# A graph-attention pass over edges: value rows weighed by VectorE in one instruction, its hand-overs spread over one more turn

## The chip, the cores and the metric

The kernel runs on one core of a Trainium2 chip. The metric is the device time of one execution in microseconds (us). Five engines work side by side and hand work to each other through semaphores: TensorE (PE, its weight loads PEld), VectorE (DVE), ScalarE (ACT), GpSimd (POOL) and SyncE (SP).

## The reference

One attention layer over a graph with 12,500 nodes and 212,500 edges (two heads of 64 channels), a layer norm, two graph convolutions and another layer norm. The change lies in the attention layer:

```python
q = q_all[dst].reshape(-1, HEADS, CH)
k = k_all[src].reshape(-1, HEADS, CH)
v = v_all[src].reshape(-1, HEADS, CH)
e = (edge_attr @ We).reshape(-1, HEADS, CH)
k = k + e
alpha = jnp.sum(q * k, axis=-1) / math.sqrt(CH)
m = jax.ops.segment_max(alpha, dst, num_segments=N)
ex = jnp.exp(alpha - m[dst])
denom = jax.ops.segment_sum(ex, dst, num_segments=N)
a = ex / (denom[dst] + 1e-16)
out_e = (v + e) * a[:, :, None]
out = jax.ops.segment_sum(out_e.reshape(-1, HEADS * CH), dst, num_segments=N)
```

## The kernel before

The kernel runs stages one after the other: node tables, a first pass over the edges, the second pass (`attention`), then node stages and two convolutions. The first pass leaves one row of 256 floats (key plus edge term, value plus edge term) for each edge in the table `kvtab2` in memory, and sorts the edges by destination. Only the second pass is touched.

The second pass goes through the sorted edges in 440 turns (`QUADS`) of 512 edges: four tiles of 128 edges, one edge in a partition. Nodes are grouped in buckets of 128; each tile belongs to one bucket. For its 512 edges q a turn needs, in this order:

- ScalarE `take` copies the four row numbers of each partition; GpSimd issues four gathers of 128 rows (`a_g`), eight buffers deep; VectorE `one_hot` writes the edge-to-node matrices (`a_hot`).
- TensorE `turn_hot` transposes the one-hots, ScalarE `turned_hot` copies them out (`a_hotT`), TensorE `query` multiplies them with the query rows of the bucket (`a_psQ`), VectorE `products` and `scores` give the scores.
- TensorE `turn_scores` lays the scores out along the free axis (`a_psS`), ScalarE `turned_scores` writes a reversed copy beside them, VectorE `maxima` runs a segmented maximum in both directions (`a_best`, one scan), ScalarE `turned_maxima` copies the reversed half (`a_fore`), TensorE `turn_back` brings both back to the edges (`a_psM`).
- VectorE `differences` and `lesser` give the score less its maximum (`a_dd`), ScalarE `weights` takes the exponential into the last column of each head in `a_wv` and forms the factor by which an earlier sum of the same node fades, and then, in eight copies of 128 x 64, multiplies each head's value row by its weight.
- TensorE `sum_up` adds the edges of a node by a product with the one-hots (`a_psA`), ScalarE `alphas` copies the fading factors, VectorE `add` brings the sums to `acc` in five instructions.

No scheduler is at work: each engine has a hand-written `body(q, r, k)` which says which turn's piece it does at which place. Before the change a turn's pieces are spread over three hand-overs: in step q VectorE scores turn q, scans turn q-1, takes the differences of q-2 and adds q-3; ScalarE weighs q-2; TensorE sums q-2 up, then turns q-1 back. The first eight and the last steps are written out, the rest is a hardware loop of eight steps. Every engine does its queue in order, so an instruction that waits holds back everything behind it. The two buffers of `a_wv`, `a_psA`, `a_dd` and `a_best` bind a turn to the one two before it; `a_psT`, `a_psQ`, `a_psS` and `a_psM` are single.

Of the kernel before, what the change touches and what calls it, by code (L numbers as in the profile page):

```python
# [22 lines left out]
P = 128  # L23
# [878 lines left out]
def attention(nc, st, a, c, q_all, acc, kvtab2, btab, order, breaks, breaks_back):  # L902
# [41 lines left out]
    fade_cut, fade_ready = sem("fade_cut"), sem("fade_ready")  # L944
    ex_ready, wv_ready, sum_ready, alpha_ready, added = sem("ex_ready"), sem("wv_ready"), sem("sum_ready"), sem("alpha_ready"), sem("added")
    block = st.enter_context(nc.Block())

    TOTAL = QUADS + 3
    EIGHTS = (QUADS - 14) // 8

    def steps(eng, body):
# [54 lines left out]
    def _(act):  # L1006
# [61 lines left out]
    def _(pe):  # L1068
# [36 lines left out]
            nc.tensor.matmul(fade_slot, f[:, 0:1], minus[:], start=False, stop=True).then_inc(m_ready, 1)  # L1105

        def sum_up(q, r):
            pe.wait_ge(wv_ready, q + 1)
            if is_loop(q) or q >= 2:
                pe.wait_ge(added, 5 * q - 4)  # L1110
            for j in range(4):
                n = VW if j == 0 else HEADS * HW
                m = nc.tensor.matmul(sums(r, j), hot[r][:, j, :], wv[r % 2][:, j, 0:n], start=True, stop=True)  # L1113
            m.then_inc(sum_ready, 1)

        def body(q, r, k):
# [4 lines left out]
            if live(q - 2):
                sum_up(q - 2, (r - 2) % 8)
            if live(q - 1):
                turn_back(q - 1, (r - 1) % 8)
# [10 lines left out]
    def _(dve):  # L1135
# [33 lines left out]
        def lesser(q, r):  # L1169
            dve.wait_ge(gap_ready, q + 1)  # L1170
            nc.vector.tensor_tensor(dd[r % 2][:], dd[r % 2][:], gap[:], ALU.min).then_inc(dd_ready, 1)

        def buckets(q):
            _, bs = nc.values_load_multi_w_load_instructions(brow[0:1, bass.ds(4 * q, 4)], engines=[mybir.EngineType.DVE],
                                                             min_val=0, max_val=NB - 1, skip_runtime_bounds_check_because="the table is clamped to the last bucket")
# [13 lines left out]
            m.then_inc(added, 1)  # L1189

        def body(q, r, k):
            p, old = (r - 1) % 8, (r - 3) % 8
            if live(q - 3):
                bs = buckets(q - 3)
# [12 lines left out]
            if live(q - 3):
                add(q - 3, old, bs, 2)
            if live(q - 1):
                maxima(q - 1, p, (q - 1) // 2 if isinstance(q, int) else 4 * k + (r - 1) // 2)  # L1210
            if live(q - 3):
                add(q - 3, old, bs, 3)
# [524 lines left out]
```

## Time and profile before

| | |
|---|---|
| Median of 3 runs | 10346.58 us (10345.83 to 10365.82) |
| Profiled execution, its own time | 10356.51 us |
| Its span, first to last instruction | 10354.6 us |
| Second pass, first to last scan | 2384.7 to 5385.5 us |
| Mean granted clock over the span | 0.665 |

The span is the time that the trace covers; the execution's own time is 1.9 us longer. Busy times are sums over instructions; a turn's length is read from the starts of the same instruction in successive turns.

### The profile page before, as it was taken

To read this page: it belongs to the slowest core of one execution; us is meant where nothing else is said; L and a number is where in the kernel's file an instruction comes from. 1 tells how busy PE (TensorE), PEld (TensorE's weight loads), DVE (VectorE), ACT (ScalarE), POOL (GpSimd) and SP (SyncE) were. 2 spreads that over 40 slices of the span, in tenths; PEclk is the share of its full clock that TensorE was granted. 3 is DMA by queue.
4 is the path that set the end of the run, shared out by engine and by line. 5 is a ranking of instruction groups with operands and counts; after the bars stand their busy time and mean duration, and the time that the engine had idled before them with its cause. 6 is when DMAs were issued, how large, how long until landed. Compare 5 with 4: busy or idle time off the path is not lost. (4 is left out here: it accounts for less than half of the span.)

```text
span 10354.6 us, 150516 instructions
## 1 busy us (share of the span) xinstructions
PE 5312.5 (51%) x31508; PEld 4556.5 (44%) x31509; DVE 7033.8 (68%) x23201; ACT 3456.5 (33%) x10808; POOL 6854.6 (66%) x6988
## 2 busy tenths in 40 slices
PE   4444444446666666666667444444446444444442
PEld 4444434445555555555555333333334333333331
DVE  4877787776766666666666666666664666666666
ACT  1344334435666666666654111111112000000001
POOL 3777777775555565556642777777773777777773
PEclk8666666667988889888887555555557555555555
DMA  6777877773222222222241222222223222222224
GB/s 158 218 232 230 237 233 230 231 221 91 78 78 78 78 79 78 78 78 78 78 78 40 53 53 53 53 53 53 53 53 43 53 53 53 53 53 53 53 53 49
DMA packets 848530, 1013.74 MB, mean 98 GB/s; under 512 B 389818, under 2 KB 680214, under 8 KB 847865
## 3 DMA queue, kind: packets, MB, share of 16 engines
q0 software_dynamic: 276992, 682.58, 26.2%
q1 hardware_dynamic: 514633, 321.44, 10.5%
q10 hardware_dynamic: 56752, 7.85, 0.5%
q8 instruction: 75, 1.23, 0.1%
q14 instruction: 78, 0.64, 0.0%
HBM read 757.74 MB, written 253.64 MB: 98 GB/s over the span
## 5 line engine op out<-in xcount | busy, mean ns | idle before, releaser
L1621 POOL DMA_INDIRECT c_g<-ltab,c_rec x3520 | 3340.8, 949 | 1156.2 <-issue 993.7
L1654 PE MATMUL c_psA<-c_g,c_hot 128*128 128x128 f32 x7040 | 1823.0, 441 | 2666.5 <-DVE c_hot L1699 2666.5
L1654 PEld LDWEIGHTS c_psA<-c_g,c_hot 128*128 128x128 f32 x7040 | 1567.5, 328 | 2921.6 <-DVE acc L1696 2855.8
L1000 POOL DMA_INDIRECT a_g<-kvtab,a_row x1760 | 1799.6, 1022 | 1219.0 <-ACT a_row L1008 783.3
L539 POOL DMA_INDIRECT acc<-kvtab,ks x1664 | 1670.8, 1004 | 506.8 <-issue 500.4
L1674 DVE SCALAR_TENSOR_TENSOR c_junk<-iota,c_rec,regA 128x128 f32<-128x128 f32 x3520 | 1030.0, 348 | 1055.5 <-DMA c_g<-ltab,c_rec 1054.6
L1629 ACT COPY c_rec<-records 128x8 f32 (+1 forms) x880 | 173.0, 197 | 3970.4 <-DVE c_hot L1699 3959.4
L1696 DVE TENSOR_TENSOR acc<-acc,c_psA 128x128 f32 x3520 | 987.5, 281 | 534.3 <-issue 492.5
L1699 DVE TENSOR_SCALAR c_hot<-iota,c_rec,c_gate 128x128 f32<-128x128 f32 x3520 | 1214.6, 346 | 0.0
L1043 ACT ACTIVATE a_wv<-a_g,a_wv 128x64 f32<-128x64 f32 x3520 | 881.1, 332 | 0.0
L612 PE MATMUL e_psT<-ident,e_rec 128*96 128x128 f32 x1664 | 384.3, 392 | 950.7 <-ACT e_rec L562 936.7
L1161 DVE TENSOR_TENSOR_SCAN a_best<-a_cut,a_best,a_psS 34x512 f32<-34x512 f32 x440 | 559.7, 1272 | 372.1 <-ACT a_psS L1018 372.1
L1113 PE MATMUL a_psA<-a_wv,a_hot 128*128 128x132 f32 x3520 | 600.4, 322 | 281.3 <-ACT a_wv L1043 280.9
L612 PEld LDWEIGHTS e_psT<-ident,e_rec 128*96 128x96 f32 x1664 | 292.5, 185 | 982.3 <-ACT e_rec L562 957.2
L623 PE MATMUL e_psE<-e_we,e_eaT 96*128 96x128 f32 x3328 | 635.0, 353 | 141.0 <-ACT e_eaT L547 119.8
L1113 PEld LDWEIGHTS a_psA<-a_wv,a_hot 128*128 128x128 f32 x3520 | 507.5, 221 | 409.3 <-DVE acc L1188 390.4
L865 DVE TENSOR_TENSOR acc<-acc,e_psE 128x1024 f32<-128x1024 f32 x416 | 498.1, 1215 | 249.8 <-PE e_psE L623 249.2
L623 PEld LDWEIGHTS e_psE<-e_we,e_eaT 96*128 96x128 f32 x3328 | 574.9, 260 | 197.2 <-ACT e_eaT L547 171.2
L1090 PE MATMUL a_psS<-ident,a_score 128*2 128x128 f32 x1760 | 265.3, 273 | 650.3 <-DVE a_best L1161 650.3
L1082 PE MATMUL a_psQ<-regA,a_hotT 128*128 x3520 | 548.1, 307 | 1.5 <-DVE a_kk L1146 1.5
L1082 PEld LDWEIGHTS a_psQ<-regA,a_hotT 128*128 128x128 f32 x3520 | 510.3, 223 | 1.9 <-issue 1.9
L1014 ACT COPY a_hotT<-a_psT 128x512 f32<-128x512 f32 x440 | 257.7, 586 | 702.7 <-PE a_psT L1073 699.7
(226 smaller groups left out, 9142.7 us busy)
## 6 DMA issues: line engine op xcount, KB each, us to landing
kvtab<-acc SPq DMA_DIRECT2D x416, 512.0 KB
c_g<-ltab,c_rec POOLq DMA_INDIRECT x3520
e_rec<-in_edge_attr SPq DMA_DIRECT2D x103, 512.0 KB
a_g<-kvtab,a_row POOLq DMA_INDIRECT x1760
acc<-kvtab,ks POOLq DMA_INDIRECT x1664
ltab<-s_trow SPq DMA_DIRECT2D x28, 451.5 KB
kvtab<-n_kv SPq DMA_DIRECT2D x14, 899.5 KB, 4.7
a_cut<-breaks SPq DMA_DIRECT2D x440, 4.0 KB
```

The lines of the kernel that those rows point to most:

```text
L539: nc.gpsimd.indirect_dma_start(out=ring[:, b % 3, j, :], out_offset=None, in_=kvtab, in_offset=bass.IndirectOffsetOnAxis(ks[:, at:at + 1]. ...
L612: m = nc.tensor.transpose(psT[n % 2][0:ATT, j * P:(j + 1) * P], rec[b % 2][:, 4 * q + j, :], c["ident"][:])
L623: m = nc.tensor.matmul(psE[n % 2][:, j * D:(j + 1) * D], eaT[n % 2][:, j * P:(j + 1) * P], we[:], start=True, stop=True)
L1000: nc.gpsimd.indirect_dma_start(out=g[r][:, j, :], out_offset=None, in_=kvtab2, in_offset=bass.IndirectOffsetOnAxis(row[r][:, j:j + 1].bitc ...
L1043: m = nc.scalar.activation(w[:, j, at:at + CH], g[r][:, j, D + h * CH:D + (h + 1) * CH], ACT.Copy, scale=w[:, j, at + CH:at + HW])
L1082: m = nc.tensor.matmul(psQ[:, j * D:(j + 1) * D], hotT[r % 2][:, j * P:(j + 1) * P], q_all[:, bass.ds(bs[j], 1), :].rearrange("p o d -> p ...
L1113: m = nc.tensor.matmul(sums(r, j), hot[r][:, j, :], wv[r % 2][:, j, 0:n], start=True, stop=True)
L1621: nc.gpsimd.indirect_dma_start(out=g[r][:, j, :], out_offset=None, in_=ltab, in_offset=bass.IndirectOffsetOnAxis(rec[r][:, j, 0:1].bitcast ...
L1654: m = nc.tensor.matmul(psA[r][:, j * D:(j + 1) * D], hot[r % 2][:, j, :], g[r][:, j, 0:D], start=True, stop=True)
L1674: m = nc.vector.scalar_tensor_tensor(junk[:, 4 * (r % 2) + j, :], c["iota"][:], rec[r][:, j, 1:2], s1, ALU.is_equal, ALU.mult, accum_out=z ...
L1696: nc.vector.tensor_tensor(at, at, psA[(r - 3) % 4][:, j * D:(j + 1) * D], ALU.add).then_inc(added, 1)
L1699: m = nc.vector.tensor_scalar(hot[p % 2][:, j, :], c["iota"][:], rec[p][:, j, 1:2], gate[p % 2][:, j:j + 1], ALU.is_equal, ALU.mult)
```

## The change

The pieces of a turn are spread over four hand-overs instead of three. In step q VectorE now adds turn q-4, weighs q-3, scans q-1 and takes the differences of q-2; ScalarE takes the exponentials of q-3; TensorE turns q-2 back before it lays out the scores of q, and sums up q-3. One step more is written out at the end (`QUADS + 4`). ScalarE's eight copies are gone: VectorE's new `weigh` multiplies all four tiles and both heads in one tensor_tensor with the weight column as a broadcast operand. ScalarE copies row numbers five turns ahead, where it was six.

```diff
-    TOTAL = QUADS + 3
+    TOTAL = QUADS + 4
...
-            nc.scalar.activation(w[0:1, 0, HEADS * HW:VW], faded[r % 2][:], ACT.Copy, bias=-1.0, scale=1.0)
-            for j in range(4):
-                for h in range(HEADS):
-                    at = h * HW
-                    m = nc.scalar.activation(w[:, j, at:at + CH], g[r][:, j, D + h * CH:D + (h + 1) * CH], ACT.Copy, scale=w[:, j, at + CH:at + HW])
-            m.then_inc(wv_ready, 1)
+            nc.scalar.activation(w[0:1, 0, HEADS * HW:VW], faded[r % 2][:], ACT.Copy, bias=-1.0, scale=1.0).then_inc(faded_ready, 1)
...
         def body(q, r, k):
-            if live(q - 3):
-                alphas(q - 3, (r - 3) % 8)
+            if live(q - 1):
+                turned_scores(q - 1, (r - 1) % 8)
+            if live(q - 4):
+                alphas(q - 4, (r - 4) % 8)
             if live(q + 2):
                 turned_hot(q + 2, (r + 2) % 8)
-            if live(q - 1):
-                turned_scores(q - 1, (r - 1) % 8)
-            if live(q - 2):
-                weights(q - 2, (r - 2) % 8)
+            if live(q - 3):
+                weights(q - 3, (r - 3) % 8)
             if live(q - 1):
                 turned_maxima(q - 1, (r - 1) % 8)
-            if live(q + 6):
-                take(q + 6, (r + 6) % 8)
+            if live(q + 5):
+                take(q + 5, (r + 5) % 8)
...
         def sum_up(q, r):
+            pe.wait_ge(faded_ready, q + 1)
             pe.wait_ge(wv_ready, q + 1)
...
+        def weigh(q, r):
+            w = wv[r % 2][:, :, 0:HEADS * HW].rearrange("p t (h w) -> p t h w", h=HEADS)
+            dve.wait_ge(ex_ready, q + 1)
+            used(dve, sum_ready, q - 1)
+            nc.vector.tensor_tensor(w[:, :, :, 0:CH], g[r][:, :, D:KE].rearrange("p t (h d) -> p t h d", h=HEADS),
+                                    w[:, :, :, CH].unsqueeze(3).broadcast_to([P, 4, HEADS, CH]), ALU.mult).then_inc(wv_ready, 1)
...
+            if live(q - 4):
+                dve.wait_ge(alpha_ready, q - 3)
+                add(q - 4, old, bs, 0)
+                add(q - 4, old, bs, 1)
             if live(q - 3):
-                dve.wait_ge(alpha_ready, q - 2)
-                add(q - 3, old, bs, 0)
+                weigh(q - 3, (r - 3) % 8)
+            if live(q - 1):
+                maxima(q - 1, p, (q - 1) // 2 if isinstance(q, int) else 4 * k + (r - 1) // 2)
+            if live(q - 4):
+                add(q - 4, old, bs, 2)
             if live(q - 2):
                 differences(q - 2, (r - 2) % 8)
-            if live(q - 3):
-                add(q - 3, old, bs, 1)
+            if live(q - 4):
+                add(q - 4, old, bs, 3)
             if live(q - 2):
                 lesser(q - 2, (r - 2) % 8)
```

What stands in the engines' queues in a step of the loop is shown at three places. ScalarE before, from the copy of the fading factors (`a_alpha`) of one step to the copy of the row numbers:

```order
L1027 ACTIVATE a_alpha<-a_psA 128x2
L1011 REGISTER_ALU
L1014 COPY a_hotT<-a_psT 128x512
L1018 COPY a_psS<-a_psS 2x512
L1033 ACTIVATE a_faded<-a_psM 1x2
L1034 ACTIVATE a_wv<-a_dd 128x4x2
L1036 ACTIVATE a_faded<-a_faded 1x2
L1039 ACTIVATE a_wv<-a_faded 1x2
L1043 ACTIVATE a_wv<-a_g,a_wv 128x64 x8
L1023 COPY a_fore<-a_best 2x512
L1008 ISA
L1008 COPY a_row<-order 128x4
```

ScalarE in the changed kernel, from the copy of the turned scores of one step to its row numbers:

```order
L1018 COPY a_psS<-a_psS 2x512
L1027 ACTIVATE a_alpha<-a_psA 128x2
L1014 COPY a_hotT<-a_psT 128x512
L1033 ACTIVATE a_faded<-a_psM 1x2
L1034 ACTIVATE a_wv<-a_dd 128x4x2
L1036 ACTIVATE a_faded<-a_faded 1x2
L1039 ACTIVATE a_wv<-a_faded 1x2
L1023 COPY a_fore<-a_best 2x512
L1008 ISA
L1008 COPY a_row<-order 128x4
```

The eight copies (`L1043 ... x8`) are gone, and the copy of the turned scores (`a_psS`) moved from behind the turned one-hots (`a_hotT`) to the head of the step. VectorE before, from the first add of a step (`acc<-acc,a_alpha,a_psA`) to the scan:

```order
L1184 SCALAR_TENSOR_TENSOR acc<-acc,a_alpha,a_psA 128x65
L1166 TENSOR_TENSOR a_dd<-a_score,a_psM 128x8
L1167 TENSOR_TENSOR a_gap<-a_score,a_psM 128x8
L1184 ISA
L1184 SCALAR_TENSOR_TENSOR acc<-acc,a_alpha,a_psA 128x65
L1171 TENSOR_TENSOR a_dd<-a_dd,a_gap 128x8
L1186 REGISTER_ALU
L1188 ISA
L1188 TENSOR_TENSOR acc<-acc,a_psA 128x130
L1159 TENSOR_TENSOR a_carry<-a_cut,a_best 2x1
L1161 SCALAR_TENSOR_TENSOR a_best<-a_cut,a_best,a_psS 34x512
```

VectorE in the changed kernel, from the first add of a step to the differences behind the scan:

```order
L1187 SCALAR_TENSOR_TENSOR acc<-acc,a_alpha,a_psA 128x65
L1187 ISA
L1187 SCALAR_TENSOR_TENSOR acc<-acc,a_alpha,a_psA 128x65
L1173 TENSOR_TENSOR a_wv<-a_g,a_wv 128x4x2x64
L1152 ISA
L1155 TENSOR_TENSOR a_carry<-a_cut,a_best 2x1
L1157 SCALAR_TENSOR_TENSOR a_best<-a_cut,a_best,a_psS 34x512
L1189 REGISTER_ALU
L1191 ISA
L1191 TENSOR_TENSOR acc<-acc,a_psA 128x130
L1162 TENSOR_TENSOR a_dd<-a_score,a_psM 128x8
L1163 TENSOR_TENSOR a_gap<-a_score,a_psM 128x8
```

The weighing (`a_wv<-a_g,a_wv`) stands new between the second add and the scan, and the differences (`a_dd`, `a_gap`) and one add moved from ahead of the scan to behind it. TensorE before, from the layout of the scores (`a_psS`) to the transposes of the one-hots (`a_psT`):

```order
L1090 MATMUL a_psS<-ident,a_score 2x128 x4
L1113 MATMUL a_psA<-a_wv,a_hot 128x132
L1113 MATMUL a_psA<-a_wv,a_hot 128x130 x3
L1099 MATMUL a_psM<-ident,a_best 128x2
L1101 MATMUL a_psM<-ident,a_best 128x2 x3
L1103 MATMUL a_psM<-ident,a_fore 128x2 x4
L1104 MATMUL a_psM<-ident,a_carry 1x2
L1105 MATMUL a_psM<-a_minus,a_fore 1x2
L1073 MATMUL a_psT<-ident,a_hot 128x128 x4
```

TensorE in the changed kernel, the same pieces:

```order
L1094 MATMUL a_psM<-ident,a_best 128x2
L1096 MATMUL a_psM<-ident,a_best 128x2 x3
L1098 MATMUL a_psM<-ident,a_fore 128x2 x4
L1099 MATMUL a_psM<-ident,a_carry 1x2
L1100 MATMUL a_psM<-a_minus,a_fore 1x2
L1085 MATMUL a_psS<-ident,a_score 2x128 x4
L1109 MATMUL a_psA<-a_wv,a_hot 128x132
L1109 MATMUL a_psA<-a_wv,a_hot 128x130 x3
L1068 MATMUL a_psT<-ident,a_hot 128x128 x4
```

The way back to the edges (`a_psM`) moved from behind the sums (`a_psA`) to ahead of the layout of the scores.

## Rows read from the trace of the kernel before

**Rows 1.** The page's busy time of each engine over the span.

```profile
PE 5312.5 (51%) x31508; PEld 4556.5 (44%) x31509; DVE 7033.8 (68%) x23201; ACT 3456.5 (33%) x10808; POOL 6854.6 (66%) x6988
```

**Rows 2.** The scan line alone: count, shortest, median, longest ns, first and last start.

```profile
L1161 DVE TENSOR_TENSOR_SCAN a_best<-a_cut,a_best,a_psS x440: 1261/1272/1273, 2384.7 to 5385.5; 34x512 f32<-34x512 f32 x147
```

**Rows 3.** Windows of the second pass: length, busy us (count), clock, DMA share, GB/s.

```profile
3200.00:4200.00 1000.00, 688.65 (x5415) 582.41 (x5413) 696.33 (x1904) 656.79 (x2495) 599.81 (x586) 0.90 0.27 78
```

**Rows 4.** Waits in 3000 to 4000 us: total us, times, longest.

```profile
POOL a_g L1000 <- ACT a_row L1008: 256.9, 141, 3.7
ACT a_hotT L1014 <- PE a_psT L1073: 226.6, 147, 2.4
...
PE a_psA L1113 <- ACT a_wv L1043: 92.2, 146, 0.7
```

**Rows 5.** Timeline of one turn: start, us, engine, line, work, idle before and its releaser.

```profile
3500.45 0.59 ACT L1014 COPY a_hotT<-a_psT 128x512 f32<-128x512 f32 x1 [1.32 <-PE a_psT L1073]
...
3500.65 0.14 DVE L1159 TENSOR_TENSOR a_carry<-a_cut,a_best 2x1 f32<-2x1 f32 x1
3500.94 0.57 ACT L1018 COPY a_psS<-a_psS 2x512 f32<-2x512 f32 x1
3501.45 0.15 ACT L1033 ACTIVATE a_faded<-a_psM 1x2 f32<-1x2 f32 x1
3501.51 0.20 ACT L1034 ACTIVATE a_wv<-a_dd 128x8 f32<-128x8 f32 x1
3501.54 1.27 DVE L1161 TENSOR_TENSOR_SCAN a_best<-a_cut,a_best,a_psS 34x512 f32<-34x512 f32 x1 [0.75 <-ACT a_psS L1018]
...
3502.04 2.00 ACT L1043 ACTIVATE a_wv<-a_g,a_wv 128x64 f32<-128x64 f32 x8
...
3502.96 0.60 PE L1090 MATMUL a_psS<-ident,a_score 128*2 128x128 f32 x4 [1.65 <-DVE a_best L1161]
...
3504.18 1.16 PE L1113 MATMUL a_psA<-a_wv,a_hot 128*128 128x132 f32 x8 [0.62 <-ACT a_wv L1043]
...
3505.27 0.38 PE L1099 MATMUL a_psM<-ident,a_best 2*128 2x2 f32 x2
...
3506.18 0.66 PE L1073 MATMUL a_psT<-ident,a_hot 128*128 128x128 f32 x4
...
3506.87 0.59 ACT L1014 COPY a_hotT<-a_psT 128x512 f32<-128x512 f32 x1 [1.32 <-PE a_psT L1073]
```

**Rows 6.** Windows of that turn and of a stretch in the next one.

```profile
3500.45:3506.87 6.42, 4.15 (x39) 3.47 (x38) 4.72 (x14) 4.48 (x18) 4.16 (x4) 1.00 0.28 83
...
3510.58:3515.20 4.62, 4.61 (x27) 4.33 (x28) 2.09 (x9) 0.88 (x3) 2.67 (x4) 0.50 0.22 64
```

**Rows 7.** Timeline, a turn later: the next copy of the turned one-hots.

```profile
3515.20 0.59 ACT L1014 COPY a_hotT<-a_psT 128x512 f32<-128x512 f32 x1 [2.30 <-PE a_psT L1073]
```

**Rows 8.** Line groups in 3000 to 4000 us: busy us, mean ns, idle before.

```profile
L1139 DVE TENSOR_TENSOR a_hot<-order,iota 128x512 f32<-128x512 f32 x146 | 98.9, 677 | 0.0
...
L1000 POOL DMA_INDIRECT a_g<-kvtab,a_row x586 | 599.3, 1023 | 400.6 <-ACT a_row L1008 256.9 <-issue 143.8
```

**Rows 9.** Timeline of the stage after: a two-input VectorE product of 896 elements.

```profile
5418.05 1.09 DVE L1548 TENSOR_TENSOR s_r<-s_r,s_sq 128x896 f32<-128x896 f32 x1
```

**Rows 10.** Timeline, GpSimd issuing gathers ahead of the first turns.

```profile
2363.68 0.95 POOL L1000 DMA_INDIRECT a_g<-kvtab,a_row  x1 [0.30 <-issue]
```

**Rows 11.** Timeline, GpSimd beside the one-hot of the turn in rows 5.

```profile
3502.92 0.68 DVE L1139 TENSOR_TENSOR a_hot<-order,iota 128x512 f32<-128x512 f32 x1
...
3503.09 1.33 POOL L1000 DMA_INDIRECT a_g<-kvtab,a_row  x1 [0.30 <-issue]
```

**Rows 12.** Timeline, second turn: scan, gather issue, one-hot.

```profile
2384.68 1.27 DVE L1161 TENSOR_TENSOR_SCAN a_best<-a_cut,a_best,a_psS 34x512 f32<-34x512 f32 x1 [1.32 <-ACT a_psS L1018]
2385.22 2.14 POOL L1000 DMA_INDIRECT a_g<-kvtab,a_row  x1 [0.30 <-issue]
2385.88 0.66 DVE L1139 TENSOR_TENSOR a_hot<-order,iota 128x512 f32<-128x512 f32 x1
```

More of the change, by code:

```diff
@@ L943, in attention @@
     score_back, scanned, fore_ready, m_ready, gap_ready, dd_ready = sem("score_back"), sem("scanned"), sem("fore_ready"), sem("m_ready"), sem("gap_ready"), sem("dd_ready")
-    fade_cut, fade_ready = sem("fade_cut"), sem("fade_ready")
+    fade_cut, fade_ready, faded_ready = sem("fade_cut"), sem("fade_ready"), sem("faded_ready")
     ex_ready, wv_ready, sum_ready, alpha_ready, added = sem("ex_ready"), sem("wv_ready"), sem("sum_ready"), sem("alpha_ready"), sem("added")
     block = st.enter_context(nc.Block())
-    TOTAL = QUADS + 3
+    TOTAL = QUADS + 4
     EIGHTS = (QUADS - 14) // 8
@@ L1038, in weights @@
             act.wait_ge(fade_ready, q + 1)
-            nc.scalar.activation(w[0:1, 0, HEADS * HW:VW], faded[r % 2][:], ACT.Copy, bias=-1.0, scale=1.0)
-            for j in range(4):
-                for h in range(HEADS):
-                    at = h * HW
-                    m = nc.scalar.activation(w[:, j, at:at + CH], g[r][:, j, D + h * CH:D + (h + 1) * CH], ACT.Copy, scale=w[:, j, at + CH:at + HW])
-            m.then_inc(wv_ready, 1)
+            nc.scalar.activation(w[0:1, 0, HEADS * HW:VW], faded[r % 2][:], ACT.Copy, bias=-1.0, scale=1.0).then_inc(faded_ready, 1)
         def body(q, r, k):
-            if live(q - 3):
-                alphas(q - 3, (r - 3) % 8)
+            if live(q - 1):
+                turned_scores(q - 1, (r - 1) % 8)
+            if live(q - 4):
+                alphas(q - 4, (r - 4) % 8)
             if live(q + 2):
                 turned_hot(q + 2, (r + 2) % 8)
-            if live(q - 1):
-                turned_scores(q - 1, (r - 1) % 8)
-            if live(q - 2):
-                weights(q - 2, (r - 2) % 8)
+            if live(q - 3):
+                weights(q - 3, (r - 3) % 8)
             if live(q - 1):
                 turned_maxima(q - 1, (r - 1) % 8)
-            if live(q + 6):
-                take(q + 6, (r + 6) % 8)
-        for q in range(6):
+            if live(q + 5):
+                take(q + 5, (r + 5) % 8)
+        for q in range(5):
             take(q, q)
@@ L1118, in body @@
                 query(q + 1, (r + 1) % 8)
+            if live(q - 2):
+                turn_back(q - 2, (r - 2) % 8)
             if live(q):
                 turn_scores(q, r)
[L1121 to L1124, printed above, removed]
+            if live(q - 3):
+                sum_up(q - 3, (r - 3) % 8)
             if live(q + 3):
@@ L1191, in body @@
         def body(q, r, k):
-            p, old = (r - 1) % 8, (r - 3) % 8
-            if live(q - 3):
-                bs = buckets(q - 3)
+            p, old = (r - 1) % 8, (r - 4) % 8
+            if live(q - 4):
+                bs = buckets(q - 4)
             if live(q):
@@ L1197, in body @@
                 scores(q, r)
+            if live(q - 4):
+                dve.wait_ge(alpha_ready, q - 3)
+                add(q - 4, old, bs, 0)
+                add(q - 4, old, bs, 1)
             if live(q - 3):
-                dve.wait_ge(alpha_ready, q - 2)
-                add(q - 3, old, bs, 0)
+                weigh(q - 3, (r - 3) % 8)
[3 more added lines that the diff above has]
+                add(q - 4, old, bs, 2)
             if live(q - 2):
                 differences(q - 2, (r - 2) % 8)
-            if live(q - 3):
-                add(q - 3, old, bs, 1)
+            if live(q - 4):
+                add(q - 4, old, bs, 3)
             if live(q - 2):
                 lesser(q - 2, (r - 2) % 8)
[L1207 to L1212, printed above, removed]
             if live(q + 3):
                 one_hot(q + 3, (r + 3) % 8)
-            if live(q - 3):
-                add(q - 3, old, bs, 4)
+            if live(q - 4):
+                add(q - 4, old, bs, 4)
         for w in wv:
```

## The prediction

> **What bounds the kernel now.** I read the page's busy times first: no engine is busy for 70% of the span (VectorE 68%, GpSimd 66%, TensorE 51%, ScalarE 33%) [rows 1], so what sets the pace has to be looked for stage by stage. The change touches the second pass alone. Its 440 scans start between 2384.7 and 5385.5 us [rows 2]: 3000.8 / 439 = 6.835 us for a turn. The window of 3200 to 4200 us shows no full engine there either: VectorE 696, TensorE 689, ScalarE 657 and GpSimd 600 us of 1000, at a mean granted clock of 0.90 [rows 3]. Engines that all idle a third of the time wait for each other, and the waits say in what shape: GpSimd for ScalarE's row numbers, ScalarE for TensorE's transposed one-hots, TensorE for ScalarE's weighed rows [rows 4]. The last two are one ring.
>
> The timeline of one turn gives that ring's length [rows 5]. From the copy of the turned one-hots at 3500.45 it is 0.49 to the copy of the turned scores, 0.51 to the Relu of the weights, 0.59 to the first of the eight value copies, 2.00 for these, 0.14 until TensorE begins to sum up, 1.09 until it begins the way back, 0.91 until it begins the transposes, and 0.69 until the next copy of turned one-hots at 3506.87. The sum is 6.42 us, the whole turn. TensorE has its work of a turn (4.15 us) and VectorE too (4.72) [rows 6]; they wait on the ring. The next turn takes 8.33 us (3506.87 to 3515.20) [rows 5, 7]; in it lies a stretch at a granted clock of 0.50, the lower level of 1.2 GHz, after full clock in the turn before [rows 6]. TensorE's part of the ring is longer there. With f such turns, 6.42 + 1.91 f = 6.835 gives f = 0.22, about one turn in five.
>
> **The change, part by part.** *The eight copies* leave ScalarE: 2.00 us out of the ring. The ring is also opened: ScalarE's weights of turn q-3 and TensorE's sums of q-3 no longer wait inside one step for the way back of q-1.
>
> *The weighing* is one tensor_tensor of 512 elements a partition on VectorE, both inputs in SBUF, one of them broadcast. No row shows it. The nearest is the one-hot, the same form and size: 677 ns [rows 8]; a longer two-input product of 896 elements took 1.09 us [rows 9]. I take 0.68, nearest by form and size; the bounds are 0.60 (it overlaps its neighbour a little) and 1.09.
>
> *What each engine then needs for a turn.* VectorE: 4.72 + 0.68 = 5.40 us [rows 6, 8], with bounds 5.32 and 5.81. TensorE: unchanged 4.15 at full clock. ScalarE: 4.48 - 2.00 = 2.48 [rows 5, 6].
>
> *The rings that stay.* The longest I find runs from scan to scan: scan end to the layout of scores 0.15 (3502.81 to 3502.96), layout 0.60, sums 1.09, transposes until ScalarE's copy 0.69, that copy until its next instruction 0.49, Relu to Exp 0.06, Exp 0.20, hand-over to VectorE 0.03 (as from 3501.51 to the scan at 3501.54), weighing 0.68, carry 0.14, scan 1.27 [rows 5, 8]. That is 5.40 us. The way back to the edges now has the time between two scans, together with the query products, so I cost its move at nothing; its cover is what VectorE does from the products to the end of the scan (weighing and scan alone are 0.68 + 1.27 = 1.95 us), and if that were gone the 0.91 us of [rows 5] would be added.
>
> *GpSimd* has the gathers. One issue takes 0.95 us and the next starts 0.30 later [rows 10]: four are 5.00 us. That is close to 5.40, and GpSimd does not run undisturbed. The issue at 3503.09, which starts while the one-hot runs, takes 1.33 instead of 0.95 [rows 11], and the mean of all issues of 3000 to 4000 us is 1023 ns, 0.08 above the undisturbed one [rows 8, 10]: 4 x 0.08 = 0.31 us a turn for one such VectorE instruction. Today this is hidden, since GpSimd waits for row numbers (256.9 us in those 147 turns, 1.75 a turn) [rows 4]. The weighing is a second instruction of that kind. I charge it the same 0.31, so GpSimd needs 5.00 + 0.31 + 0.31 = 5.62 us, more than VectorE and the ring. The bounds: nothing, if no issue starts under the weighing (5.31); and 2.14 - 0.94 = 1.20 us, which an issue lost where the one-hot stood queued directly behind a scan [rows 12] (6.51). I take 0.31, since in the loop no long instruction stands directly ahead of the weighing.
>
> The Trainium skill bears on this (GPSIMD Engine Reference, section 1, Specifications): GpSimd's SBUF interfaces are shared with VectorE, with contention for VectorE instructions that have two SBUF inputs. It speaks against the change, and the two rows of 3502.92 and 3503.09 agree with it: 1.33 against 0.95. If by that rule GpSimd stood still for the whole weighing, the sum would be 5.31 + 0.68 = 5.99 us a turn, an estimate, and some 9980 us; by the row it is 5.62.
>
> *The rest.* Row numbers are copied five turns ahead instead of six; five turns of 5.6 us cover an issue of 5 us amply. The extra wait of the sums (`faded_ready`) is for an instruction that follows the Exp and is over long before the weighing ends. The hand-over over four steps adds one step at the end, at most 5 us once.
>
> *The sum.* A turn of 5.62 us instead of 6.835 over 439 turns saves 533 us; less 5 is 528. Against the profiled execution's own 10356.5 us this gives 9828. That execution lies 10 us above the median of the runs shown (10346.6), so I forecast 9818 us. It assumes that the granted clock stays at 1.00: TensorE idles 6.42 - 4.15 = 2.27 us a turn now, and 1.47 then.
>
> **The rivals.** (B) *GpSimd loses nothing to the weighing*: VectorE and the ring set 5.40. For it: GpSimd pauses 0.30 of each 1.25 us, and part of the weighing falls there. Against it: the one-hot has the same pauses and costs 0.31. Time: 1.435 x 439 - 5 = 625 saved, 9722.
>
> (C) *The clock still falls in every fifth turn.* Then the ring pays 1.91 / 5 = 0.38 on top of 5.40 or 5.62, 5.78 to 6.00; at 5.90 it saves 405, 9941. For it: 0.90 now. Against it: TensorE idles less, and gathers made ahead in a long turn are not lost.
>
> (D) *The weighing costs GpSimd 1.20 us*, as it was in the second turn [rows 12]: 6.51 a turn, 138 saved, 10209. Against it: it needs a long instruction directly ahead of the weighing, and there stand two adds.
>
> (E) *Slower: GpSimd loses 1.20 us to both*, the weighing behind an add and the one-hot, which now stands directly behind `lesser`: 5.00 + 2.40 = 7.40 us a turn, 248 + 5 lost, 10600. It decides from a loss of 6.835 - 5.00 = 1.83 us a turn on. For it are only the two first turns of the pass, where the one-hot stood behind the scan.
>
> **How the numbers follow.** The forecast (a turn of 5.45 to 5.85; its own range 9743 to 9919) has 0.42, B 0.20, C 0.20, D 0.12, E 0.06. The time is the forecast's. The range reaches from a little under B, where VectorE's overlap gives 5.32 (9687), to the far end of C (6.00, 9985) and the near half of D, where the weighing costs 0.9 (6.2, 10070): 9680 to 10070, with E and most of D outside. No change and slower are told apart from faster at 0.2%, some 21 us, about what a measurement of this kernel can tell. All of A to D lie beyond it on the fast side: 0.93, with 0.01 for the edge of D, and 0.06 for E.
>
> **What would show it.** Scans 5.6 us apart; the weighing's group at 0.68 us; gather issues with a mean near 1.10 us (0.95 + 0.62 / 4), two of four lengthened; GpSimd's wait for row numbers nearly gone, and VectorE's products waiting for the gathers; ScalarE's copies gone, 2.5 us of work a turn; the clock at 1.00 in the windows of the pass. The sum is wrong if scans are 5.40 apart with GpSimd waiting (B), if every fifth is longer with the clock at 0.50 (C), or if issues of 2 us appear (D, E). A wait that I have overlooked would show as an engine's idle time under a releaser that is none of these, above all VectorE at the weighing for the Exp, or TensorE at the way back.

## The result, and the profile after

The changed kernel takes 9653.5 us (median of four runs, 9647.7 to 9661.4) against 10348.5 us for the kernel before in the same series: a ratio of 0.9326 (95% interval 0.9309 to 0.9342). That is faster, as forecast, but 165 us below the forecast of 9818 and 26 us below the low end of the range.

The scan line of the changed kernel, with the same columns as in [rows 2]:

```profile
L1157 DVE TENSOR_TENSOR_SCAN a_best<-a_cut,a_best,a_psS x440: 1260/1261/1264, 2388.7 to 4687.1; 34x512 f32<-34x512 f32 x147
```

(4687.1 - 2388.7) / 439 = 5.236 us for a turn, where it was 6.835. The difference of 1.599 us times 439 is 702 us. The profiled executions differ by 10356.5 - 9661.4 = 695; of the missing 7 us, 4.0 lie before the first scan (2388.7 against 2384.7) and 3.4 behind the last one, up to the end of the span. The whole gain is therefore in the length of a turn.

The window of 3200 to 4200 us [rows 3], and the page's busy times [rows 1]:

```profile
3200.00:4200.00 1000.00, 786.33 (x7150) 684.45 (x7149) 974.26 (x2706) 490.61 (x1740) 736.20 (x775) 0.98 0.35 103
```

```profile
PE 5034.0 (52%) x31508; PEld 4371.7 (45%) x31509; DVE 7164.4 (74%) x23641; ACT 2604.1 (27%) x7288; POOL 6735.4 (70%) x6988
```

VectorE is now busy for 974 us of 1000, where it was 696: the pass has one full engine. GpSimd's 736 us leave out the pauses between its issues. The clock is 0.98. With 775 issues in the window, four a turn, a turn takes 1000 / (775 / 4) = 5.16 us here.

VectorE through one turn and into the next (the same view as [rows 5]):

```profile
3499.74 0.68 DVE L1135 TENSOR_TENSOR a_hot<-order,iota 128x512 f32<-128x512 f32 x1
3500.34 0.28 DVE L1191 TENSOR_TENSOR acc<-acc,a_psA 128x130 f32 x1
3500.54 0.68 DVE L1142 TENSOR_TENSOR a_kk<-a_g,a_psQ 128x512 f32<-128x512 f32 x1
3501.26 0.69 DVE L1146 TENSOR_REDUCE a_score<-a_kk 128x8 f32<-128x512 f32 x1
3501.86 0.46 DVE L1187 SCALAR_TENSOR_TENSOR acc<-acc,a_alpha,a_psA 128x65 f32 x2
3502.24 0.68 DVE L1173 TENSOR_TENSOR a_wv<-a_g,a_wv 128x512 f32<-128x512 f32 x1
3502.85 0.14 DVE L1155 TENSOR_TENSOR a_carry<-a_cut,a_best 2x1 f32<-2x1 f32 x1
3502.92 1.26 DVE L1157 TENSOR_TENSOR_SCAN a_best<-a_cut,a_best,a_psS 34x512 f32<-34x512 f32 x1
3504.11 0.25 DVE L1191 TENSOR_TENSOR acc<-acc,a_psA 128x130 f32 x1
...
3504.78 0.68 DVE L1135 TENSOR_TENSOR a_hot<-order,iota 128x512 f32<-128x512 f32 x1
3505.39 0.28 DVE L1191 TENSOR_TENSOR acc<-acc,a_psA 128x130 f32 x1
3506.15 0.69 DVE L1142 TENSOR_TENSOR a_kk<-a_g,a_psQ 128x512 f32<-128x512 f32 x1 [0.48 <-issue]
```

From one-hot to one-hot it is 5.04 us (3499.74 to 3504.78) and nothing stands in brackets: VectorE waits for nobody. The only idle time shown is at 3506.15, 0.48 us under "issue". The waits of 3000 to 4000 us (the same view as [rows 4]) show how often that comes: 24 times in 193 turns, every eighth turn, where the hardware loop of eight steps begins again and the products (`a_kk`) stand first in its body.

```profile
ACT a_fore L1023 <- DVE a_best L1157: 355.4, 193, 2.3
POOL a_g L1000 <- issue: 235.3, 712, 1.7
...
POOL a_g L1000 <- ACT a_row L1008: 31.3, 61, 1.8
...
DVE a_kk L1142 <- issue: 11.5, 24, 0.5
DVE a_wv L1173 <- ACT a_wv L1034: 7.5, 10, 0.8
```

GpSimd's wait for row numbers fell from 256.9 to 31.3 us, and VectorE waits 7.5 us in all for the Exp at the weighing. The 355.4 us in which ScalarE waits for the scan are time of an engine that is not the limit. GpSimd's own pauses (235.3 / 712 = 0.33 us each) and its issues below (734.8) make 970 of the 1000 us: it is nearly as full as VectorE. The groups of the same stretch [rows 8] have the weighing at 687 ns beside the one-hot at 684, and the issue of a gather at 951 ns, where it was 1023:

```profile
L1000 POOL DMA_INDIRECT a_g<-kvtab,a_row x773 | 734.8, 951 | 266.6 <-issue 235.3 <-ACT a_row L1008 31.3
...
L1173 DVE TENSOR_TENSOR a_wv<-a_g,a_wv 128x512 f32<-128x512 f32 x193 | 132.7, 687 | 7.5 <-ACT a_wv L1034 7.5
...
L1135 DVE TENSOR_TENSOR a_hot<-order,iota 128x512 f32<-128x512 f32 x193 | 132.0, 684 | 0.0
```

### The profile page after: what moved, and what is told of

It is laid out like the page before. It is cut to its first block and busy times, and to the rows that moved or that the text cites. A ratio compares the mean times of both kernels' runs of the same rounds, so it can differ in the third digit from the quotient of the medians.

```text
span 9659.6 us, 148353 instructions
## 1 busy us (share of the span) xinstructions
PE 5034.0 (52%) x31508; PEld 4371.7 (45%) x31509; DVE 7164.4 (74%) x23641; ACT 2604.1 (27%) x7288; POOL 6735.4 (70%) x6988
## 5 line engine op out<-in xcount | busy, mean ns | idle before, releaser
L1000 POOL DMA_INDIRECT a_g<-kvtab,a_row x1760 | 1675.0, 952 | 651.1 <-issue 527.0
L1077 PE MATMUL a_psQ<-regA,a_hotT 128*128 x3520 | 515.3, 290 | 332.1 <-ACT a_hotT L1014 330.2
L1077 PEld LDWEIGHTS a_psQ<-regA,a_hotT 128*128 128x128 f32 x3520 | 439.6, 196 | 426.3 <-issue 426.1
L1109 PE MATMUL a_psA<-a_wv,a_hot 128*128 128x132 f32 x3520 | 501.9, 289 | 1.5 <-ACT a_wv L1039 1.5
L1023 ACT COPY a_fore<-a_best 2x512 f32<-2x512 f32 x440 | 271.5, 617 | 814.8 <-DVE a_best L1157 814.8
L1109 PEld LDWEIGHTS a_psA<-a_wv,a_hot 128*128 128x128 f32 x3520 | 461.9, 203 | 14.4 <-ACT a_wv L1039 1.8
L735 DVE TENSOR_TENSOR e_buf<-e_psS,e_buf 128x1024 f32<-128x1024 f32 x328 | 400.2, 1220 | 75.6 <-ACT e_psS L584 58.0
L584 ACT COPY e_psS<-e_buf 128x1024 f32<-128x1024 f32 x314 | 325.2, 1036 | 453.7 <-DVE e_buf L736 423.7
```

The costliest lines, as they stand in the source:

```text
L1000: nc.gpsimd.indirect_dma_start(out=g[r][:, j, :], out_offset=None, in_=kvtab2, in_offset=bass.IndirectOffsetOnAxis(row[r][:, j:j + 1].bitc ...
L1077: m = nc.tensor.matmul(psQ[:, j * D:(j + 1) * D], hotT[r % 2][:, j * P:(j + 1) * P], q_all[:, bass.ds(bs[j], 1), :].rearrange("p o d -> p ...
```

## The experiments

All times are medians of four or five runs, each with the kernel before (four to nine runs) on the same chip; the ratio is to that one. The columns in the middle are of 3000 to 4000 us, the turn is that of the scan line over the whole pass.

| kernel | us | ratio (95%) | us per turn | VectorE busy | mean issue, ns | GpSimd's wait for rows, us | clock |
|---|---|---|---|---|---|---|---|
| before | 10348.5 to 10366.2 | 1 | 6.835 | 696 | 1023 | 256.9 | 0.90 |
| changed | 9653.5 | 0.9326 (0.9309 to 0.9342) | 5.236 | 974 | 951 | 31.3 | 0.98 |
| hand-overs alone | 9613.2 | 0.9284 (0.9268 to 0.9299) | 5.130 | 894 | 958 | 10.9 | 0.96 |
| weighing alone | 10302.7 | 0.9946 (0.9929 to 0.9962) | 6.719 | 773 | 1055 | 213.1 | 0.74 |
| one-hot twice | 9916.0 | 0.9577 (0.9561 to 0.9593) | 5.826 | 971 | 959 | 171.3 | 0.93 |
| one-hot behind the scan | 10002.5 | 0.9660 (0.9643 to 0.9676) | 6.008 | 874 | 1198 | none | 0.85 |
| take early (in before) | 10507.1 | 1.0151 (1.0134 to 1.0168) | 7.147 | 657 | 983 | 315.9 | 0.79 |
| three tiles on VectorE | 9673.7 | 0.9333 (0.9321 to 0.9346) | 5.241 | 947 | 966 | 16.4 | 0.94 |
| two tiles | 9625.4 | 0.9293 (0.9278 to 0.9309) | 5.139 | 949 | 965 | 4.3 | 0.95 |
| one tile | 9635.8 | 0.9292 (0.9279 to 0.9304) | 5.137 | 928 | 969 | 11.6 | 0.94 |

### Which part of the change gives the gain

*Hand-overs alone.* The changed kernel with four hand-overs, but ScalarE keeps the eight copies and VectorE doesn't weigh. The new order of the pieces and the row numbers five turns ahead stay in it, so it shows what the change gives without the weighing; no run separates these parts from the added step:

```diff
...
+            for j in range(4):
+                for h in range(HEADS):
+                    at = h * HW
+                    m = nc.scalar.activation(w[:, j, at:at + CH], g[r][:, j, D + h * CH:D + (h + 1) * CH], ACT.Copy, scale=w[:, j, at + CH:at + HW])
+            m.then_inc(wv_ready, 1)
...
-            if live(q - 3):
-                weigh(q - 3, (r - 3) % 8)
```

> The hand-overs over four steps alone; ScalarE keeps its eight copies and VectorE weighs nothing. Theory V (in the changed kernel VectorE's own queue, end to end 5.04 us a turn, sets the pace): VectorE has 5.04 - 0.61 = 4.43 us a turn left, so the pace passes to the next in line. That is GpSimd's four issues (4 x 1.25 = 5.00 us) or ScalarE's ring with TensorE (sums 1.09, transposes 0.69, copy of the one-hots 0.49, small ones 0.59, eight copies 2.00, hand-over 0.14 = 5.00 us). Some 5.05 to 5.3 us a turn, 9580 to 9690 us in all, about the time of the changed kernel. Rival theory (taking the copies off ScalarE is what brought the gain): ScalarE's 2.00 us stay in the ring, 6.0 us a turn or more, over 9990 us.

It took 9613.2 us: all of the gain, and a little more. In its groups and waits GpSimd has no room left:

```profile
L1000 POOL DMA_INDIRECT a_g<-kvtab,a_row x786 | 753.1, 958 | 247.0 <-issue 236.1 <-ACT a_row L1008 10.9
```

```profile
PE a_psA L1114 <- ACT a_wv L1043: 69.1, 111, 0.9
ACT a_hotT L1014 <- PE a_psT L1073: 63.2, 191, 0.8
...
DVE a_dd L1167 <- PE a_psM L1105: 46.7, 120, 1.5
...
POOL a_g L1000 <- ACT a_row L1008: 10.9, 34, 0.8
```

753.1 us of issues and 247.0 us of pauses fill the 1000 us, and only 10.9 of it is put down to row numbers: 34 times 0.32 us in the mean, about the length of any other pause. 1000 / (786 / 4) is 5.09 us a turn, four issues with their pauses. ScalarE's wait for the transposed one-hots, 226.6 us before [rows 4], is 63.2; that of the sums for the weighed rows, 92.2 before, is 69.1 and still there. VectorE, at 894 us, now waits now and then for the way back (46.7 us).

*Weighing alone.* The kernel before with its three hand-overs; the eight copies are VectorE's one instruction, directly behind the scan:

```diff
...
-            for j in range(4):
-                for h in range(HEADS):
...
+            nc.scalar.activation(w[0:1, 0, HEADS * HW:VW], faded[r % 2][:], ACT.Copy, bias=-1.0, scale=1.0).then_inc(faded_ready, 1)
...
             if live(q - 1):
                 maxima(q - 1, p, (q - 1) // 2 if isinstance(q, int) else 4 * k + (r - 1) // 2)
+            if live(q - 2):
+                weigh(q - 2, (r - 2) % 8)
```

> VectorE weighs in one instruction, but the hand-overs stay three and the order of the pieces that of the kernel before; the weighing stands directly behind the scan. If the ring of the kernel before still holds, the sums can start when the layout of the scores is done (0.62 us earlier than before, 3503.56 in place of 3504.18) and the rest of the ring stays: 6.42 - 0.62 = 5.80 us a turn at full clock, with every fifth turn longer at the lower clock 6.1 to 6.2 in the mean, 9980 to 10070 us. If the copies were all that mattered (rival), the turn falls to VectorE's 5.04 us and the time to about 9650 us.

It took 10302.7 us and gained 0.5%, where I had expected 9980 to 10070 us. Two of its scans with the weighing and a row of GpSimd, and the windows of this turn and the two after it, from scan to scan:

```profile
3500.41 1.27 DVE L1157 TENSOR_TENSOR_SCAN a_best<-a_cut,a_best,a_psS 34x512 f32<-34x512 f32 x1
...
3501.21 1.88 POOL L1000 DMA_INDIRECT a_g<-kvtab,a_row  x1 [0.30 <-issue]
3501.61 0.66 DVE L1173 TENSOR_TENSOR a_wv<-a_g,a_wv 128x512 f32<-128x512 f32 x1
...
3506.36 1.27 DVE L1157 TENSOR_TENSOR_SCAN a_best<-a_cut,a_best,a_psS 34x512 f32<-34x512 f32 x1 [0.54 <-ACT a_psS L1018]
```

```profile
3500.41:3506.36 5.95, 4.14 (x37) 3.44 (x37) 5.28 (x14) 2.56 (x11) 4.71 (x5) 1.00 0.31 90
3506.36:3513.49 7.13, 5.62 (x36) 5.03 (x37) 5.23 (x14) 2.58 (x11) 5.59 (x6) 0.70 0.30 89
3513.49:3521.32 7.83, 7.00 (x39) 6.08 (x39) 5.35 (x14) 2.57 (x11) 4.34 (x5) 0.50 0.29 85
```

The first of these turns takes 5.95 us at a clock of 1.00, 0.47 less than the 6.42 of [rows 5]. But the next two take 7.13 and 7.83, at 0.70 and 0.50, with the same work in them. The mean clock is 0.74 against 0.90 before; with two levels of 1.0 and 0.5 that is 2 x (1 - 0.74) = 0.52 of the time at the lower one, where it was 0.20. The mean turn is 6.72. Most of what the shorter ring gave went to the clock. The issue of 1.88 us also stands here: it began at 3501.21 under the scan, with the weighing queued behind that. It didn't set the pace, since GpSimd still waited 213.1 us for row numbers.

*Both again on one chip*, with no edit, since 0.4% is little:

> The changed kernel once more, on one chip with the next one: 9640 to 9670 us.

> The hand-overs alone once more, on one chip with the changed kernel. Theory: GpSimd's four issues (5.0 us) set its turn and VectorE's queue (5.04 us, and 0.57 at each loop edge) that of the changed kernel, so it stays 30 to 50 us under the changed kernel, 9600 to 9625 us. If the difference seen was one of chips (rival), the two agree within 0.2%.

The changed kernel took 9653.1 us (9644.4 to 9655.1, ratio 0.9320, interval 0.9305 to 0.9336) and the hand-overs alone 9615.9 (9609.1 to 9620.2, ratio 0.9288, 0.9273 to 0.9304). No run of the one lies among those of the other: with the longer hand-overs in place, moving the weighing to VectorE costs 37 us, 0.4%.

### What limits the changed kernel

*One-hot twice.* VectorE writes the one-hots of a turn a second time, to a buffer that nobody reads:

```diff
+            used(dve, spared, q)
+            nc.vector.tensor_tensor(spare[:], order[:, 1, bass.ds(4 * q, 4)].unsqueeze(2).broadcast_to([P, 4, P]),
+                                    c["iota"][:].unsqueeze(1).broadcast_to([P, 4, P]), ALU.is_equal).then_inc(spared, 1)
             nc.vector.tensor_tensor(hot[r][:], order[:, 1, bass.ds(4 * q, 4)].unsqueeze(2).broadcast_to([P, 4, P]),
```

> The changed kernel with the one-hot of each turn computed a second time into a spare tile, directly ahead of the real one: 0.60 us more in VectorE's queue (start to start), at a place that lies off the ring from scan over TensorE and ScalarE to the weighing. Theory V: VectorE has no idle time in a turn, so all of it shows, 5.04 + 0.60 = 5.64 us a turn, 440 x 0.60 = 264 us more, about 9917 us. Theory G (GpSimd's 5.00 us and what the products with two inputs cost it): no more than one further stall of 0.3, at most 9780 us. Theory R (the ring of 5.40 us as predicted, in truth some 5.0): the queue piece has slack, about 9650 to 9700 us.

```profile
3504.58 0.69 DVE L1138 TENSOR_TENSOR a_spare<-order,iota 128x512 f32<-128x512 f32 x1
...
3505.19 0.68 DVE L1140 TENSOR_TENSOR a_hot<-order,iota 128x512 f32<-128x512 f32 x1
```

```profile
L1162 DVE TENSOR_TENSOR_SCAN a_best<-a_cut,a_best,a_psS x440: 1259/1260/1264, 2386.4 to 4944.1; 34x512 f32<-34x512 f32 x147
```

The second one-hot starts 0.61 us behind the first, and a turn is 5.826 - 5.236 = 0.59 us longer; 9916.0 us. The clock fell a little too (0.93 for 0.98), but the turns at full clock alone say the same: their median goes from 5.05 to 5.65 us. What is added to VectorE's queue comes out in full, while GpSimd goes back to waiting for row numbers (171.3 us). VectorE is the limit of the changed kernel.

*Fewer tiles on VectorE.* VectorE weighs the last three, two or one tile of a turn and ScalarE copies the others (two tiles shown; the gathers then also wait for ScalarE's part):

```diff
...
+            for j in range(2):
+                for h in range(HEADS):
...
-            nc.vector.tensor_tensor(w[:, :, :, 0:CH], g[r][:, :, D:KE].rearrange("p t (h d) -> p t h d", h=HEADS),
-                                    w[:, :, :, CH].unsqueeze(3).broadcast_to([P, 4, HEADS, CH]), ALU.mult).then_inc(wv_ready, 1)
+            nc.vector.tensor_tensor(w[:, 2:4, :, 0:CH], g[r][:, 2:4, D:KE].rearrange("p t (h d) -> p t h d", h=HEADS),
+                                    w[:, 2:4, :, CH].unsqueeze(3).broadcast_to([P, 2, HEADS, CH]), ALU.mult).then_inc(wv_ready, 1)
```

> The changed kernel with the weighing halved: VectorE weighs two of the four tiles, ScalarE the other two with four copies behind the fading factors. Theory V: VectorE falls to 5.04 - 0.27 = 4.77 us a turn, and the next limit, GpSimd's 5.00 us, takes over almost at once; the 0.57 us at each loop edge can hide behind it. From 5.19 us a turn in the loop to 5.0 to 5.1: 40 to 85 us less, 9570 to 9615 us. Theory G: GpSimd sets the pace already, no change, 9640 to 9665 us. Theory R: ScalarE's four copies (1.00 us) lie beside the ring, but the sums wait for them; 9650 us or more.

> The changed kernel with one of the four tiles weighed by ScalarE (two copies), three by VectorE. If VectorE's queue is the limit at 5.04 us and GpSimd's issues are the next at 5.00, taking 0.13 us off VectorE (128 of 512 elements) is already more than the difference between the two, and the loop edges (0.57 us in eight turns, 0.07 a turn) hide as well: the time falls nearly as far as with two tiles (9625), 9620 to 9635 us. If VectorE sets the pace all the way down (rival, the gain is in proportion to what it sheds), 0.13 us a turn give 57 us, 9596 us, and two tiles would have given twice that.

> The changed kernel with one tile weighed by VectorE and three by ScalarE (six copies). VectorE has 4.6 us a turn, ScalarE 2.5 + 1.5 = 4.0, GpSimd its 5.0: GpSimd sets the pace, and the time is that of the kernels with no tile or two on VectorE, 9600 to 9630 us. If a shorter ring of ScalarE still helped (rival), it falls under 9590 us.

The weighing takes 423 ns for two tiles, 556 for three and 289 for one. Two tiles and one tile took 9625.4 and 9635.8 us, each a little above its forecast (9570 to 9615 and 9600 to 9630), and neither below the hand-overs alone. The groups of GpSimd and of the weighing with two tiles show the next limit, as with the hand-overs alone:

```profile
L1001 POOL DMA_INDIRECT a_g<-kvtab,a_row x787 | 759.2, 965 | 242.4 <-issue 238.1 <-ACT a_row L1009 4.3
...
L1179 DVE TENSOR_TENSOR a_wv<-a_g,a_wv 128x256 f32<-128x256 f32 x196 | 82.9, 423 | 22.3 <-ACT a_wv L1035 22.3
```

Three tiles missed its forecast of 9620 to 9635 us: it took 9673.7 us, by its ratio not told apart from the changed kernel. Two successive turns, from scan to scan, show what the shorter weighing gave and where it was lost:

```profile
3484.68:3489.59 4.91, 3.96 (x40) 3.45 (x39) 4.88 (x16) 3.02 (x12) 3.69 (x5) 1.00 0.35 103
3489.59:3495.91 6.32, 6.16 (x47) 5.52 (x46) 5.06 (x17) 2.87 (x12) 4.80 (x6) 0.73 0.36 108
```

The first, at full clock, takes 4.91 us, 0.13 less than the 5.04 of the changed kernel, which is the shorter weighing (687 - 556 ns). The next one takes 6.32 at a clock of 0.73. Such turns come more often here. Counted over the whole pass, 83 of the 439 turns have a clock under 0.99 and take 6.31 us in the mean, where the changed kernel has 40 of 6.30; the other turns fall from 5.13 to 4.99 us. The two nearly cancel. Why the clock falls more often isn't shown, and it doesn't by itself tell three tiles from two: that run has 81 such turns, but its turns are shorter at either clock (4.92 and 6.11 us).

### What the weighing and the one-hot cost GpSimd

*One-hot behind the scan.* The changed kernel with the one-hot moved to where the second turn of [rows 12] had it:

```diff
             if live(q - 1):
                 maxima(q - 1, p, (q - 1) // 2 if isinstance(q, int) else 4 * k + (r - 1) // 2)
+            if live(q + 3):
+                one_hot(q + 3, (r + 3) % 8)
...
-            if live(q + 3):
-                one_hot(q + 3, (r + 3) % 8)
```

> The changed kernel with the one-hot moved to stand directly behind the scan on VectorE (ahead of the third add instead of behind lesser). VectorE's work is the same, 5.04 us a turn. Theory P (GpSimd loses time only where a gather issue starts while a two-input VectorE instruction runs or stands queued behind a running one): scan and one-hot together then hold GpSimd back for some 1.2 + 0.55 = 1.75 us, longer than the 1.25 us from issue to issue, so a start always falls into it: at least 0.5 us lost a turn, 5.5 us or more, 9770 to 9870 us, with single issues of 1.5 us or more and GpSimd no longer waiting for row numbers. Theory N (the long issues of the first turns had another cause): no change, 9640 to 9670 us, issues 0.95 us.

```profile
3502.99 1.26 DVE L1157 TENSOR_TENSOR_SCAN a_best<-a_cut,a_best,a_psS 34x512 f32<-34x512 f32 x1
...
3503.25 2.41 POOL L1000 DMA_INDIRECT a_g<-kvtab,a_row  x1 [0.30 <-issue]
3504.18 0.65 DVE L1135 TENSOR_TENSOR a_hot<-order,iota 128x512 f32<-128x512 f32 x1
```

```profile
L1000 POOL DMA_INDIRECT a_g<-kvtab,a_row x667 | 798.8, 1198 | 203.3 <-issue 203.3
```

The issue that starts under the scan, with the one-hot queued behind, takes 2.41 us, and the mean issue 1198 ns: 4 x (1.198 - 0.951) = 0.99 us a turn. GpSimd becomes the limit, a turn takes 4 x (1.198 + 0.30) = 5.99 us, and the time is 10002.5 us: the loss is larger than I had forecast (9770 to 9870 us).

*Take early.* The kernel before, with the copy of the row numbers moved ahead of `turned_maxima` on ScalarE, so that the issues start at other moments of VectorE's turn:

```diff
-            if live(q - 1):
-                turned_maxima(q - 1, (r - 1) % 8)
             if live(q + 6):
                 take(q + 6, (r + 6) % 8)
+            if live(q - 1):
+                turned_maxima(q - 1, (r - 1) % 8)
```

> The kernel before with one edit: ScalarE copies the row numbers ahead of the reversed maxima instead of behind them, 0.62 us earlier, which releases GpSimd 0.64 us earlier in the turn. Theory P: the fourth issue then starts about 0.45 us ahead of the one-hot and covers it with its middle, so nothing is lost: the mean issue falls from 1023 to 945 to 960 ns. The time does not move (10330 to 10370 us), since GpSimd waits in that kernel. If each two-input product has a price of its own, as the prediction charged it (rival), the mean issue stays at 1010 to 1030 ns.

```profile
3505.86 1.27 DVE L1161 TENSOR_TENSOR_SCAN a_best<-a_cut,a_best,a_psS 34x512 f32<-34x512 f32 x1 [0.75 <-ACT a_psS L1018]
...
3506.64 1.14 POOL L1000 DMA_INDIRECT a_g<-kvtab,a_row  x1 [0.31 <-issue]
...
3507.24 0.68 DVE L1139 TENSOR_TENSOR a_hot<-order,iota 128x512 f32<-128x512 f32 x1
```

```profile
3507.24:3513.75 6.51, 4.15 (x37) 3.47 (x37) 4.75 (x15) 4.44 (x19) 3.98 (x5) 1.00 0.30 84
```

The issue beside the one-hot now starts 0.60 us ahead of it, not 0.17 behind, and under the scan (3505.86 to 3507.13). It takes 1.14 us instead of 1.33; the mean is 983 ns, between the 945 to 960 of my theory and the 1010 to 1030 of its rival. So the loss does depend on the moment, but it didn't vanish as I had expected. The kernel became slower: a turn of 6.51 us (3507.24 to 3513.75) where 6.42 stood before, at a clock of 1.00, and a mean clock of 0.79 over the stretch. The forecast of an unmoved time (10330 to 10370 us) failed. Of the 0.31 us by which the mean turn grew, 0.09 are in the turn at full clock, and the rest comes with the lower clock; why it is lower there stays open.

## Why the prediction was right and wrong

**The ring.** Right in its mechanism. I read a ring of 6.42 us as the bound and said that the longer hand-overs open it; the hand-overs alone give the whole 7%, and there GpSimd sets the pace in the ring's place. One of the ring's two waits falls from 226.6 to 63.2 us; the other, 69.1 of 92.2, stays but no longer decides. The other half of that step, that the eight copies leave the ring, isn't what gained: the copies may stay on ScalarE. I hadn't separated the two.

**GpSimd's turn of 5.62 us.** This is the step that failed, by the size of its two last terms. I charged 0.31 us a turn for the one-hot and 0.31 for the weighing. The mean issue is 951 ns. Of the 586 issues in 3000 to 4000 us of the kernel before, the 470 that lasted under 0.96 us have a mean of 0.945; against that both instructions cost 4 x (0.951 - 0.945) = 0.02 us a turn. The rows show why (GpSimd, and the weighing of the turn after; the other two products stand above at 3502.24 and 3504.78):

```profile
3502.11 0.94 POOL L1000 DMA_INDIRECT a_g<-kvtab,a_row  x1 [0.30 <-issue]
...
3504.60 0.95 POOL L1000 DMA_INDIRECT a_g<-kvtab,a_row  x1 [0.30 <-issue]
...
3507.16 0.94 POOL L1000 DMA_INDIRECT a_g<-kvtab,a_row  x1 [0.30 <-issue]
...
3507.85 0.69 DVE L1173 TENSOR_TENSOR a_wv<-a_g,a_wv 128x512 f32<-128x512 f32 x1
```

The first two products each lie inside an issue that began 0.13 or 0.18 us before them, and the issue takes its 0.94 or 0.95 all the same. The third begins 0.69 us into its issue, in the last third, and that one takes 0.94 too.

The long issues began elsewhere: while the product ran (1.33, [rows 11]), or under a scan with the product first in the queue behind it (2.14 in [rows 12], 1.88, 2.41). All four end 0.82 or 0.83 us after the end of the product: 3504.42 - 3503.60, 2387.36 - 2386.54, 3503.09 - 3502.27 and 3505.66 - 3504.83. They look as if they were held until the product is through. The three issues above, which began ahead of the product while an add or the reduction ran, were not held. The 1.14 doesn't fit: it began under a scan with an add and the one-hot behind it, but ended at 3507.78, ahead of the one-hot's end at 3507.92. What held it stays open.

I had made a price for each instruction out of a price for a place. The experiment with the one-hot behind the scan shows that the place decides: the same instruction then costs 0.99 us a turn. That the issues of the changed kernel begin at harmless places (10 of 772 took over 1.00 us) I hadn't worked out. The prediction had it as a bound only, and why they fall there no run shows.

The Trainium skill (GPSIMD Engine Reference, section 1, Specifications) has GpSimd's SBUF interfaces shared with VectorE, with contention for instructions that have two SBUF inputs. The 2.41 agrees with that in kind; the estimate of 5.99 us a turn and 9980 us, for a GpSimd that stands still under the weighing, isn't borne out by the 0.94 and 0.95 here.

**VectorE's 5.40 us, and rival B.** This would have missed too. With GpSimd's loss gone, 5.40 gave 9722, and the run came out 69 us lower. The low end of the range stood on this term too: at 5.32 it gave 9687, which the run also undercuts. A turn at full clock, away from the loop's edge, is 5.04. A record holds a tail that the next instruction overlaps: the reduction is 0.69 long but the adds start 0.60 behind its start, the two adds 0.46 with the weighing 0.38 behind theirs, the weighing 0.68 with the carry 0.61 behind, the carry 0.14 with the scan 0.07 behind. The busy time of the window of before counts an overlap once, but a tail that runs into idle time whole, and VectorE was idle behind the reduction, an add and the carry (0.64, 0.21 and 0.75 us in the turn of [rows 5]). With the weighing, which I added whole, these four tails are 0.31 of the 0.36 us. Back come 0.06 us for the loop's edge (11.5 / 193) and, with the lower clock, 5.16 in the window; the 27 turns outside 2460 to 4600 us take 5.92 and raise the mean to 5.236. The range did know of the overlap (5.32), but for the weighing alone.

The Trainium skill says (VectorE: DVE Perf Modes, section "The DRAIN you can't avoid") that VectorE empties its pipe behind each instruction, and that a next one which isn't held back starts earlier. The 0.60 and 0.61 beside records of 0.68 agree with the second half.

**The ring from scan to scan, also 5.40.** Shorter as well. The same steps in the changed kernel:

```profile
3504.32 0.60 PE L1085 MATMUL a_psS<-ident,a_score 128*2 128x128 f32 x4 [0.29 <-DVE a_best L1157]
...
3504.76 1.06 PE L1109 MATMUL a_psA<-a_wv,a_hot 128*128 128x132 f32 x8
...
3505.65 0.60 PE L1068 MATMUL a_psT<-ident,a_hot 128*128 128x128 f32 x4
...
3506.36 0.58 ACT L1014 COPY a_hotT<-a_psT 128x512 f32<-128x512 f32 x1 [0.34 <-PE a_psT L1068]
...
3506.91 0.20 ACT L1034 ACTIVATE a_wv<-a_dd 128x8 f32<-128x8 f32 x1
```

From the start of the scan at 3502.92 to the layout it is 1.40, to the sums 0.44 (I took 0.60), to the transposes 0.89 (1.09), to ScalarE's copy 0.71 (0.69), to the Exp 0.55 (0.55), Exp and hand-over 0.23, weighing 0.61 and carry 0.07: 4.90 us. It lies under VectorE's 5.04, so it sets nothing; VectorE waited for the Exp ten times in 193 turns. Part of the error is the same one, durations added where starts follow each other sooner (0.16 at the layout, 0.07 each at the weighing and the carry). Another 0.20 is that the transposes follow the sums sooner than in the kernel before, where the way back stood between them.

**The rest of the steps.** The weighing at 0.68 us measured 0.687. The way back costs nothing: the differences wait for it nowhere in the changed kernel's waits. Row numbers five turns ahead are enough (31.3 us of wait). The added step was put at 5 us at most; what lies outside the scans grew by 7 in all. The clock, assumed at 1.00, is 0.98, so rival C, a lower clock in every fifth turn, didn't come: 40 of the 439 turns have one, about one in eleven. In two of the experiments (weighing alone, take early) a lower clock cost more than the effect under test.

**Rivals D and E.** The price that they took, 1.20 us for one issue, lies between the 0.94 and 1.46 (1.88 and 2.41 against 0.94 and 0.95) of the two experiments in which a product stood directly behind the scan. That condition was named rightly; it isn't met in this order of VectorE's queue.

The best version is the hand-overs alone, 9613 to 9616 us: there GpSimd's four issues are the limit and ScalarE, at 873 us of 1000, has room for the copies. The limits of the two engines lie close together (5.04 + 0.06 = 5.10 us on VectorE with the weighing, 5.09 on GpSimd), which is why moving 0.6 us between VectorE and ScalarE changes so little.

## What to carry to other kernels

Where no engine is full, count the ring and the hand-overs first: it was the new hand-overs, a turn spread over one step more and its pieces put in another order, that gave 7%, and relieving one engine of 2 us without that gave 0.5%. For an engine with a full queue add the starts from one instruction to the next, not the busy times, which were 0.36 us in 5.4 too long here. And before an instruction is moved to an engine that is near full, ask whether the engine that had it was a limit at all.

## What the runs showed of the hardware

- Whether a gather's issue on GpSimd is held up by a two-input VectorE product depends on where the issue begins. Begun 0.13, 0.18 or 0.69 us ahead of the product, while an add or the reduction ran, it took 0.94 to 0.95 us; begun 0.17 us after the product's start 1.33; begun under a scan with the product next in the queue 1.88 to 2.41. The issues of the last two kinds ended 0.82 or 0.83 us after the product.
- The granted clock doesn't follow the length of a turn: 0.98 at turns of 5.04 us, 0.94 at 4.91, 0.74 at 5.95, 0.90 at 6.42, 0.79 at 6.51. The runs don't tell why. From a turn at full clock to the mean of the pass it is 5.95 to 6.72 with the weighing alone and 6.51 to 7.15 with the early take.
- A full VectorE queue stands idle for 0.48 us each time the hardware loop begins again. No run was made with a longer loop.
